# A transformer of five stages: row maxima 1.5 head pairs ahead, GpSimd's split behind the gaps, a recurrent layer with interleaved value blocks, routing with less on VectorE

## Chip, cores and metric

The kernel runs on one core of a Trainium2 chip. The metric is the device time of one execution in microseconds. The engines are TensorE (PE; its weight loads PEld), VectorE (DVE), ScalarE (ACT), GpSimd (POOL) and SyncE (SP), each with its own queue of instructions in a fixed order, tied together by semaphores.

## What is computed

Eight sequences of 1024 tokens, 128 wide, go through an embedding, a recurrent layer, a small step on nibbles, attention, and a mixture of 64 experts. The parts that the change touches:

```python
h = take(weight, x); h = h + rwkv(layernorm(h)); h = h + nibble(layernorm(h))
# rwkv: k, v, r from h and h shifted; wkv scan; x + (sigmoid(r) * wkv) @ Wo
#       kk = relu(fk @ Fk) ** 2 ; kv = kk @ Fv ; x + sigmoid(fr @ Fr) * kv
# attention, 8 heads of 16, up to 5 levels, each on the last one's output:
qkv = x @ w_qkv + b_qkv
attn = softmax(q @ k.T * D ** -0.5); out = attn @ v
entropy = mean(-sum(attn * log(attn))) / log(T)     # a level below 0.8 adds the next
# experts: top 2 of 64 by sigmoid, 256 places each, filled in token order
scores = sigmoid(xf @ gate_w.T); top_scores, top_idx = top_k(scores, 2)
top_scores = 2.5 * top_scores / (top_scores.sum(-1) + 1e-20)
pos = cumsum(one_hot(top_idx))[top_idx] - 1          # a pair's place at its expert
shared = silu(xf @ sw1) * (xf @ sw3) @ sw2
```

## The kernel before

Four stages run one after the other; with these inputs two levels of attention run.

**Recurrent layer** (`stage_rwkv`, 0 to 526 us). A step works on three batches at once: the front part of batch f (normalise, projections, the scan), the back part of b = f - 1 (hidden layer and gate), the end of e = f - 2. On VectorE a step is, in order: normalise (L297), the end's scaling (L386), the back's norm, the exponents' arguments (from L315), the mix (L362, L364), the scan, then the gate (`back_gate`, L371: it waits for `kv_done`, the last of the eight value matmuls), the statistics of the next embedding (`emb_stats`), the residual (L352) and the nibble (L378). TensorE makes four hidden blocks (each 2 matmuls, after ScalarE's relu of the block two before), the receptance gate, and only then the four value blocks.

**Attention** (`stage_attention`, 526 to 2838 us). A level has 32 slots, one for each pair of heads (p = 0 to 3) of each batch, and a slot has 16 steps. In a step TensorE makes three things: scores turned for the exponential (L1352), a unit, that is a tile of scores whose row maxima are wanted (L1314, 4 matmuls), and the products with the values (L1359). ScalarE makes the exponential (L1241), VectorE the unit's maxima (L995, 1.22 us each; a unit has two PSUM buffers, so unit i + 2 waits for the maxima of unit i). The unit at slot s is of pair s + 2. When all 16 of a pair are there, `join_groups` (L1002) joins them, `split_max` (L1014 to L1021, four small VectorE operations with drains between) writes each maximum as three bf16 parts, TensorE turns them ("m", L1321), `copy_max` copies them and a DMA puts them beside q and k. Other uses of the PSUM tile `misc` are placed in a slot by `uses_at`: "x0", "x1" (turning the input), "qa", "qb" (projections of q and k), "t0" to "t7" (token-major projections, placed by `TM_AT`), "p1" and "o0" (outputs). GpSimd does, per slot and in this order, the gaps (L896, after the join), values (L880 to L882), squares (L914 on), the halving of the gaps `room_of` (L889, L906, L908), the `split` of q and k into bf16 parts (L861, L863, L865), and the addition of the output (L872). The split's result goes to DRAM and back (`s_qa<-parts_dram`) before the units of that batch can start. A level begins with a prologue without exponentials in which the units of pairs 0 and 1 are made.

**Routing** (`stage_route`, 2838 to 3141 us). A step has the front part of batch f (residual L1634, norm L1652, turned input, shared expert, L1658 to L1664) and the routing of batch b = f - 1 (scores, reciprocal L1678, top 2, one-hot, a running count over the 8 token tiles L1705, ranks L1825 and L1826, slots L1732), then GpSimd scatters b's rows with 16 indirect DMAs (L1614). The experts and the combination follow and are not touched.

Of the kernel before, what the change touches and what calls it, by code (L numbers as in the profile page):

```python
# [14 lines left out]
P = 128  # L15
# [29 lines left out]
def stage_rwkv(nc, io, H_tok, X_tok, scratch, ident, slot_x, pair_y):  # L45
    with ExitStack() as ctx:
# [27 lines left out]
        exponent = sb("exponent", [P, TPB])  # L74
# [13 lines left out]
        rs = [sb(f"rs{n}", [P, TPB]) for n in range(N_LN)]  # L88
        nmean = [sb(f"nmean{n}", [P, TPB]) for n in range(N_LN)]
        nb = [sb(f"nb{n}", [P, TPB]) for n in range(N_LN)]  # L90
        rs_ln1 = sb("rs_ln1", [P, TPB])
# [78 lines left out]
        with nc.Block() as block:  # L170
# [20 lines left out]
            def _(pool):  # L191
# [9 lines left out]
                def rstd_emb(f):  # L201
                    r, v = rs[LN_EMB], rs_ln1
                    pool.wait_ge(var_ready[LN_EMB], f + 1)
                    pool.tensor_tensor(r[:, :], veps[LN_EMB][:, :], exponent[:, :], ALU.pow)
                    pool.drain()
                    pool.tensor_tensor(v[:, :], mv[LN_EMB][:, :, 1], r[:, :], ALU.mult)
                    pool.drain()
                    pool.tensor_tensor(v[:, :], v[:, :], r[:, :], ALU.mult)
                    pool.drain()
                    pool.tensor_scalar(v[:, :], v[:, :], LN_EPS, None, ALU.add)  # L210
                    pool.drain()
                    pool.tensor_tensor(v[:, :], v[:, :], exponent[:, :], ALU.pow)
                    pool.drain()
                    pool.tensor_tensor(v[:, :], v[:, :], r[:, :], ALU.mult)
                    pool.tensor_tensor(nb[LN_EMB][:, :], nmean[LN_EMB][:, :], r[:, :], ALU.mult).then_inc(rstd_ready[LN_EMB], 1)

                def rstd(n, count):
                    pool.wait_ge(var_ready[n], count)
                    pool.tensor_tensor(rs[n][:, :], veps[n][:, :], exponent[:, :], ALU.pow)
                    pool.drain()  # L220

                def step(f, b, e, emb_next=True):
                    if e is not None:
# [15 lines left out]
                    if b is not None:  # L239
                        rstd(LN_NIB, b + 1)  # L240
                        pool.tensor_tensor(nb[LN_NIB][:, :], nmean[LN_NIB][:, :], rs[LN_NIB][:, :], ALU.mult)
                        pool.tensor_scalar(rs[LN_NIB][:, :], rs[LN_NIB][:, :], 1.0, None,
                                           ALU.add).then_inc(rstd_ready[LN_NIB], 1)
                    if f is not None:

                        pool.tensor_tensor(emb_x2, emb_kept, x2, ALU.add).then_inc(sum_ready, 1)
# [14 lines left out]
            def _(dve):  # L261
# [23 lines left out]
                def ln_stats(n, tile):  # L285
# [7 lines left out]
                    dve.tensor_scalar(veps[n][:, :], mv[n][:, :, 1], LN_EPS, None, ALU.add).then_inc(var_ready[n], 1)  # L293
# [54 lines left out]
                def front_out(f):  # L348

                    dve.wait_ge(x1_ready, f + 1)  # L350
                    dve.wait_ge(wo_done, f + 1)
# [15 lines left out]
                def back_gate(b):  # L367
# [3 lines left out]
                    dve.tensor_tensor(rk[:, :], gateB[:, :], B0[:, :], ALU.mult).then_inc(rk_ready, 1)  # L371
# [18 lines left out]
                def step(f, b, e, emb_next=True):  # L390
                    if f is not None:
                        front_norm(f)
                    if e is not None:
                        end_attention(e)
                    if b is not None:
                        back_norm(b)
                    if f is not None:
# [3 lines left out]
                    if f is not None:  # L401
                        front_wkv(f)
                    if b is not None:
                        back_gate(b)
                    if f is not None:
                        if emb_next:
                            emb_stats(f + 1)
                        front_out(f)
                    if b is not None:
                        back_nibble(b)  # L410
# [11 lines left out]
            def _(act):  # L422
# [15 lines left out]
                def step(f, b, e):  # L438
# [10 lines left out]
                    if e is not None:  # L449
                        act.wait_ge(rstd_ready[LN_ATT], e + 1)  # L450
# [1653 lines left out]
```

## Time and profile before

| | us |
|---|---|
| median of 3 runs | 3377.06 (3373.88 to 3378.42) |
| profiled execution: its own time | 3386.61 |
| profiled execution: span | 3384.8 |
| recurrent layer, 0 to 526 | 526 |
| attention: prologue of level 0, to 620 | 94 |
| level 0, 32 slots, 620 to about 1669 | 1049 |
| level 1, 32 slots, 1769 to about 2816 | 1047 |
| routing, 2838.5 to 3141.4 | 303 |
| experts and combination | 243 |

The profiled execution took 9.6 us more than the median (0.28%). Read the stages separately: over the whole span TensorE is busy 79%, but 95% in the slots of attention and about half in the recurrent layer and in routing, where VectorE leads. In attention a step's time is the distance between the starts of the first L1359 of two steps. "Idle before" and its releaser say what came last.

### The profile page before, as it was taken

To read this page: it belongs to the slowest core of one execution; us is meant where nothing else is said; L and a number is where in the kernel's file an instruction comes from. 1 tells how busy PE (TensorE), PEld (TensorE's weight loads), DVE (VectorE), ACT (ScalarE), POOL (GpSimd) and SP (SyncE) were. 2 spreads that over 40 slices of the span, in tenths; PEclk is the share of its full clock that TensorE was granted. 3 is DMA by queue.
4 is the path that set the end of the run, shared out by engine and by line. 5 is a ranking of instruction groups with operands and counts; after the bars stand their busy time and mean duration, and the time that the engine had idled before them with its cause. 6 is when DMAs were issued, how large, how long until landed. Compare 5 with 4: busy or idle time off the path is not lost. (4 is left out here: it accounts for less than half of the span.)

```text
span 3384.8 us, 57908 instructions
## 1 busy us (share of the span) xinstructions
PE 2671.1 (79%) x17373; PEld 1244.5 (37%) x17373; DVE 2341.4 (69%) x4505; ACT 1627.6 (48%) x2841; POOL 1260.7 (37%) x1940
## 2 busy tenths in 40 slices
PE   2767664999999999999779999999999995553461
PEld 1333321344444444444314444444444442332230
DVE  5888855777777777777367777777777762886224
ACT  2535341456565666565516565666656563331110
POOL 4344413324342433343124333333333321455562
PEclk8878785899999999999959999999999997776675
DMA  1500001011010110110010011010110100000436
GB/s 48 187 6 12 6 0 44 20 50 37 30 48 32 37 45 24 47 39 21 3 57 30 30 48 36 33 48 24 45 39 20 52 8 7 23 11 9 109 93 166
DMA packets 138047, 137.40 MB, mean 41 GB/s; under 512 B 39611, under 2 KB 104153, under 8 KB 137728
## 3 DMA queue, kind: packets, MB, share of 16 engines
q1 hardware_dynamic: 127488, 122.28, 11.2%
q0 software_dynamic: 10240, 11.25, 1.2%
q8 instruction: 154, 2.52, 0.3%
q14 instruction: 165, 1.35, 0.1%
HBM read 79.44 MB, written 63.05 MB: 42 GB/s over the span
## 5 line engine op out<-in xcount | busy, mean ns | idle before, releaser
L1241 ACT ACTIVATE s_pt<-s_scoreT 128x512 f32<-128x512 f32 x2048 | 1110.9, 596 | 760.2 <-PE s_scoreT L1352 607.6
L995 DVE TENSOR_REDUCE s_mg<-s_score 128x32 f32<-128x1024 f32 x1024 | 1242.7, 1222 | 263.7 <-PE s_score L1314 233.9
L1359 PE MATMUL s_psV<-s_pt,s_v_aug 128*64 128x512 f32 x4096 | 1070.9, 597 | 1.3 <-ACT s_oT L1225 0.9
L1314 PE MATMUL s_score<-s_ka,s_qa 96*64 96x512 bf16 x4096 | 652.6, 394 | 62.2 <-DMA s_qa<-parts_dram 38.8
L1352 PE MATMUL s_scoreT<-s_qa,s_ka 99*64 99x512 bf16 x4096 | 650.9, 384 | 49.4 <-ACT s_pt L1241 38.2
L1352 PEld LDWEIGHTS s_scoreT<-s_qa,s_ka 99*64 99x64 bf16 x4096 | 239.6, 109 | 601.5 <-ACT s_pt L1241 419.0
L896 POOL TENSOR_TENSOR s_mg<-s_mg,s_mx 128x512 f32<-128x512 f32 x64 | 67.0, 1047 | 1022.4 <-DVE s_mx L1002 1022.4
L1359 PEld LDWEIGHTS s_psV<-s_pt,s_v_aug 128*64 128x64 f32 x4096 | 301.7, 136 | 175.1 <-ACT s_oT L1225 22.3
L1314 PEld LDWEIGHTS s_score<-s_ka,s_qa 96*64 96x64 bf16 x4096 | 247.1, 111 | 278.1 <-DVE s_mg L995 74.5
L1614 POOL DMA_INDIRECT slot_x<-s_rows,s_slot_b x128 | 127.9, 999 | 118.7 <-DVE s_slot_b L1732 79.4
L1927 POOL DMA_INDIRECT pair_y<-s_ye,s_xe x128 | 125.1, 977 | 72.5 <-issue 37.3
L889 POOL TENSOR_TENSOR s_mg<-s_mg 128x256 f32<-128x256 f32 (+4 forms) x320 | 126.1, 394 | 69.7 <-issue 17.9
L861 POOL TENSOR_TENSOR s_parts<-s_qk,s_parts 128x1024 bf16<-128x1024 f32 x32 | 68.0, 2126 | 156.1 <-ACT s_parts L1221 156.1
L889 POOL TENSOR_TENSOR s_sq<-s_sq 128x256 f32<-128x256 f32 (+3 forms) x256 | 109.7, 429 | 38.1 <-issue 2.6
L1982 DVE TENSOR_TENSOR s_gT<-s_sg,s_psH 128x256 f32<-128x256 f32 x32 | 13.5, 421 | 155.3 <-ACT s_sg L1972 155.3
L1295 PE MATMUL s_misc<-s_w_tm,s_xT 128*64 128x384 f32 x512 | 113.0, 523 | 6.3 <-DVE s_qkv L1030 4.7
L994 DVE TENSOR_REDUCE s_all_low<-s_score 128x1 f32<-128x32 f32 x64 | 12.2, 191 | 150.0 <-PE s_score L1314 150.0
L1030 DVE TENSOR_TENSOR s_qkv<-s_misc,s_b_tm 128x384 f32<-128x384 f32 x128 | 71.1, 555 | 64.6 <-PE s_misc L1295 64.3
L1370 PEld LDWEIGHTS s_misc<-ident,s_oT 128*64 128x64 f32 x2048 | 86.0, 140 | 77.0 <-issue 77.0
L1941 PE MATMUL s_psX<-ident,s_xe 128*128 128x128 f32 x128 | 27.4, 353 | 100.4 <-DMA s_w<-in_w 100.4
L490 PE MATMUL s_psB<-s_fk,s_w_fk 128*128 128x512 f32 x128 | 75.7, 743 | 39.0 <-DVE s_fk L364 22.6
L485 PE MATMUL s_psF<-ident,s_den 128*128 128x128 f32 x64 | 15.7, 427 | 102.8 <-DVE s_den L297 102.8
(267 smaller groups left out, 3353.6 us busy)
## 6 DMA issues: line engine op xcount, KB each, us to landing
parts_dram<-s_parts SPq DMA_DIRECT2D x32, 768.0 KB, 3.3
s_ka<-parts_dram SPq DMA_DIRECT2D x128, 96.0 KB
s_qa<-parts_dram SPq DMA_DIRECT2D x128, 96.0 KB
slot_x<-s_empty SPq DMA_DIRECT2D x16, 516.0 KB, 7.0
s_xe<-slot_x SPq DMA_DIRECT2D x32, 258.0 KB, 2.8
pair_y<-s_empty SPq DMA_DIRECT2D x16, 512.0 KB, 7.0
s_ka<-parts_dram SPq DMA_DIRECT2D x128, 64.0 KB
s_qa<-parts_dram SPq DMA_DIRECT2D x128, 64.0 KB
```

Source lines behind the costliest of these rows:

```text
L490: last = pe.matmul(dst[:, bass.ts(h, HALF)], w, src[:, bass.ts(h, HALF)], start=start, stop=stop)
L889: pool.tensor_tensor(tile[:, :, 0:width], tile[:, :, 0:width], tile[:, :, width:2 * width], ALU.add)
L995: dve.tensor_reduce(mg[s % 2][:, i, :], score[:, i % 2, :, :].rearrange("p b n -> p (b n)").rearrange("p (g n) -> p g n", g=GROUPS), AX.X, ...
L1030: dve.tensor_tensor(qkv[:, j, :], misc[:, 0:3 * D], b_tm[:, :], ALU.add).then_inc(misc_free, 1)
L1241: act.activation(pt[:, h, i % 2, :], scoreT[:, h, :], ACT.Exp, scale=SCALE).then_inc(exp_done, 1)
L1295: last = pe.matmul(misc[c * TILE:(c + 1) * TILE, 0:3 * D], xT[:, bass.ts(2 * j + c, TILE)], w_tm[:, :], start=True, stop=True)
L1314: last = pe.matmul(score[c * TILE:(c + 1) * TILE, i % 2, half, :], qa[r][0:KROWS, h, bass.ts(2 * t + c, TILE)], ka[r][0:KROWS, h, bass.ts( ...
L1352: last = pe.matmul(scoreT[c * TILE:(c + 1) * TILE, h, :], ka[p][:, h, bass.ts(2 * t + c, TILE)], qa[p][:, h, bass.ts(th, HALF)], start=Tru ...
L1359: last = pe.matmul(psV[h * VW:(h + 1) * VW, :], v_aug[p][:, t, h, :], pt[:, h, i % 2, :], start=(t == 0), stop=(t == TPB - 1))
L1370: last = pe.matmul(misc[c * TILE:(c + 1) * TILE, j * 2 * OW:(j + 1) * 2 * OW], oT[:, th, bass.ts(2 * j + c, TILE)], used, start=True, stop ...
L1614: pool.indirect_dma_start(out=slot_x, out_offset=bass.IndirectOffsetOnAxis(ap=slot_b[:, k, j:j + 1], axis=0), in_=rows[k][:, j, :], in_off ...
L1927: pool.indirect_dma_start(out=pair_y, out_offset=bass.IndirectOffsetOnAxis(ap=xe[r][:, u, D:ROW].bitcast(I32), axis=0), in_=ye[r][:, u, :] ...
```

## The change

**Attention.** A unit at slot s and step i is of pair s + 1 in the first eight steps (its last eight tiles) and of pair s + 2 in the last eight. The prologue has 8 units of pair 1 instead of 16. So the wait for pair s + 2's q and k moves from step 0 to step 8; `join_groups` moves from step 1 to step 7, `split_max` from step 3 to step 8, "m" from 8 to 10, "o0" from 10 to 12, ScalarE's `raise_gaps` from 4 to 12. `TM_AT` is rewritten, and `uses_at` with it:

```diff
-TM_AT = {1: {9: 0, 13: 1, 14: 2, 15: 3}, 2: {9: 4, 13: 5}, 3: {4: 6, 6: 7}}
+TM_AT = {1: {13: 0, 15: 1}, 2: {1: 2, 13: 3, 15: 4}, 3: {1: 5, 4: 6, 6: 7}}
+AHEAD = STEPS // 2
...
+def unit_at(s, i):
+    pair, j = (s + 1, i + AHEAD) if i < AHEAD else (s + 2, i - AHEAD)
+    return (pair, j) if pair < SLOTS else None
...
-    if s < SLOTS - 1 and i == 8:
+    if s < SLOTS - 1 and i == 10:
         uses += ["m"]
...
-                        if i == 1 and with_max(s):
-                            join_groups(s + 1)
...
-                        if i == 3 and with_max(s):
+                        if i == AHEAD - 1 and with_max(s):
+                            join_groups(s + 1)
+                        if i == AHEAD and with_max(s):
                             split_max((p + 1) % PAIRS, s + 1)
...
-                        if with_unit(s):
-                            if i % TPB == 0:
-                                pe.wait_ge(qk_in[r][i // TPB], fill(level, s + 2) * (16 * N_QK))
-                            unit(r, i, (g + 2) * STEPS + i)
+                        if unit_at(s, i) is not None:
+                            pair, j = unit_at(s, i)
+                            if j % TPB == 0:
+                                pe.wait_ge(qk_in[pair % PAIRS][j // TPB], fill(level, pair) * (16 * N_QK))
+                            unit(pair % PAIRS, j, (level * SLOTS + pair) * STEPS + j)
```

GpSimd's slot: values, then the output's addition and the next batch's staging, then squares, gaps, split, and last the halving (for p = 3: values, gaps, squares).

**Recurrent layer.** `rstd_emb` raises a tile of 16 columns to the power once, where it raised two tiles of 8 with four small operations between and after; the nibble of a batch moves from the end of its step to the next one, between L297 and the back's norm, and the end's scaling behind that; `emb_stats` moves ahead of `back_gate`. On TensorE:

```diff
-                        for j in range(HID // P):
-                            hidden_block(j, b)
+                        hidden_block(0, b)
+                        hidden_block(1, b)
+                        if f is not None:
+                            pe.wait_ge(gate_ready, f + 1)
+                        for j in range(2):
+                            hidden_block(j + 2, b)
+                            value_block(j, b)
                         pe.wait_ge(relu_out, 4 * b + 3)
                         shifted(B1, TO_FR, hB).then_inc(fr_done, 1)
+                        value_block(2, b)
                         pe.wait_ge(relu_out, 4 * b + 4)
-                        for j in range(HID // P):
-                            last = wide(B0, w_fv[:, j, :], hidden[:, j, :], start=(j == 0), stop=(j == HID // P - 1))
-                        last.then_inc(kv_done, 1)
+                        value_block(3, b).then_inc(kv_done, 1)
```

The value blocks collect in `F1`, from which ScalarE has to have made the front's gate. ScalarE turns the back's norm into `hB` ahead of the end's normalisation.

**Routing.** GpSimd adds the bias to all eight batches ahead of the steps (8 operations), where it did one in each. The norm is made by 8 ScalarE operations that write into the rows to be scattered (three sets of rows and slots). The two reciprocals of VectorE are those of small tiles. The running count becomes eight more matmuls of `rank`:

```diff
-                    dve.tensor_scalar(score[:, :, :], score[:, :, :], 1.0, None, ALU.add)
-                    dve.drain()
-                    dve.reciprocal(score[:, :, :], score[:, :, :])
+                    dve.tensor_scalar(score[:, :, :], score[:, :, :], -1.0, -1.0, ALU.mult, ALU.add)
...
-                    for j in range(TPB):
-                        dve.tensor_tensor(cum[:, j + 1, :], cum[:, j, :], sel[:, j, :], ALU.add)
-                        dve.drain()
...
+                    for j in range(1, TPB):
+                        pe.matmul(ps_rank[:, j * EXPERTS:N_SCORES], ones[:, :], chosen_all[:, 0:N_SCORES - j * EXPERTS],
+                                  start=False, stop=False)
...
+                            last = act.activation(rows[i][0][:, j, 0:D], H_tok[:, f * TPB + j, :], ACT.Identity,
+                                                  bias=nmr[:, j:j + 1], scale=rs[:, j:j + 1])
```

In all listings of the order, names of before and after stand for the same operations at line numbers about 7 or 8 apart.

GpSimd in a slot of attention with p = 1, ahead of the split of q and k; before:

```order
L889 TENSOR_TENSOR s_mg<-s_mg 128x16x4
L889 TENSOR_TENSOR s_mg<-s_mg 128x16x2
L889 TENSOR_TENSOR s_mg<-s_mg 128x16
L906 TENSOR_SCALAR s_bound<-s_mg 128x16
L908 TENSOR_TENSOR s_all_room<-s_all_room,s_bound 128x16
L30 ISA
L861 TENSOR_TENSOR s_parts<-s_qk,s_parts 128x1024
L863 TENSOR_TENSOR s_qk<-s_qk,s_parts 128x1024
L865 TENSOR_TENSOR s_parts<-s_qk,s_parts 128x1024
```

The same place after:

```order
L926 COPY s_kn<-s_sq 128x16
L903 TENSOR_TENSOR s_mg<-s_mg,s_mx 128x512
L906 TENSOR_SCALAR s_all_room<-s_mx 128x16
L30 ISA
L868 TENSOR_TENSOR s_parts<-s_qk,s_parts 128x1024
L870 TENSOR_TENSOR s_qk<-s_qk,s_parts 128x1024
L872 TENSOR_TENSOR s_parts<-s_qk,s_parts 128x1024
L896 TENSOR_TENSOR s_mg<-s_mg 128x16x16
```

Before, the three splits stand behind the halving of the gaps and all squares; now they follow at once on the gap (L903), which waits for the join.

VectorE in a slot, from the maxima that follow the join to the split of the maxima; before (the join stands two rows ahead):

```order
L995 TENSOR_REDUCE s_mg<-s_score 128x32
L1052 TENSOR_REDUCE s_dots<-s_prod 128x4x2
L1054 TENSOR_TENSOR s_dots<-s_dots,s_rz 128x4x2
L1057 COPY s_all_z<-s_zs 128x16
L1059 TENSOR_TENSOR s_all_dot<-s_mx,s_dots 128x16
L990 REGISTER_ALU
L995 TENSOR_REDUCE s_mg<-s_score 128x32
L1014 TENSOR_SCALAR s_mparts<-s_mx 128x16
L1016 SCALAR_TENSOR_TENSOR s_mrest<-s_mx,s_mparts 128x16
L1019 CAST s_mparts<-s_mrest 128x16
L1021 TENSOR_TENSOR s_mparts<-s_mrest,s_mparts 128x16
```

After, with the join (L1010) among them:

```order
L1003 TENSOR_REDUCE s_mg<-s_score 128x32
L1010 TENSOR_REDUCE s_mx<-s_mg 128x16
L1012 TENSOR_TENSOR s_all_low<-s_all_low,s_mx 128x1
L998 ISA
L1002 TENSOR_REDUCE s_all_low<-s_score 128x1
L1003 TENSOR_REDUCE s_mg<-s_score 128x32
L1022 TENSOR_SCALAR s_mparts<-s_mx 128x16
L1024 SCALAR_TENSOR_TENSOR s_mrest<-s_mx,s_mparts 128x16
L1027 CAST s_mparts<-s_mrest 128x16
L1029 TENSOR_TENSOR s_mparts<-s_mrest,s_mparts 128x16
```

Between the join and the split of the maxima stood two units' maxima and the row sums (L1052 to L1059); now it is one unit's maxima with the lowest score (L1002).

VectorE at the end of a step of the recurrent layer; before (L371 is the gate, L287 to L293 the statistics of the next embedding, L352 the residual):

```order
L346 TENSOR_TENSOR s_y<-s_num,s_den 128x1024
L371 TENSOR_TENSOR s_rk<-s_gateB,s_psB 128x1024
L287 BN_STATS s_stats<-s_emb 128x6 x8
L290 BN_AGGR s_mv<-s_stats 128x2 x8
L292 TENSOR_SCALAR s_nmean<-s_mv 128x8
L293 TENSOR_SCALAR s_veps<-s_mv 128x8
L352 TENSOR_TENSOR ACC<-s_x,s_psF 128x1024
L287 BN_STATS s_stats<-ACC 128x6 x8
L290 BN_AGGR s_mv<-s_stats 128x2 x8
L292 TENSOR_SCALAR s_nmean<-s_mv 128x8
L293 TENSOR_SCALAR s_veps<-s_mv 128x8
```

After:

```order
L344 TENSOR_TENSOR s_y<-s_num,s_den 128x1024
L281 BN_STATS s_stats<-s_emb 128x6 x8
L284 BN_AGGR s_mv<-s_stats 128x2 x8
L286 TENSOR_SCALAR s_nmean<-s_mv 128x8
L289 TENSOR_SCALAR s_veps_emb<-s_mv 128x8
L290 TENSOR_SCALAR s_veps_emb<-s_mv 128x8
L371 TENSOR_TENSOR s_rk<-s_gateB,s_psF 128x1024
L352 TENSOR_TENSOR ACC<-s_x,s_psF 128x1024
L281 BN_STATS s_stats<-ACC 128x6 x8
L284 BN_AGGR s_mv<-s_stats 128x2 x8
L286 TENSOR_SCALAR s_nmean<-s_mv 128x8
L290 TENSOR_SCALAR s_veps<-s_mv 128x8
```

The statistics moved ahead of the gate, and behind the residual's statistics the nibble is gone from this step.

## Rows read from the trace of the kernel before

**Rows 1.** The page: its span.
```profile
span 3384.8 us, 57908 instructions
```

**Rows 2.** Four stretches: length, busy by engine, clock, DMA share, GB/s.
```profile
0.00:526.00 526.00, 310.95 (x833) 150.24 (x833) 397.18 (x939) 210.21 (x281) 199.44 (x199) 0.82 0.13 42
620.00:1561.80 941.80, 899.28 (x6680) 407.02 (x6678) 711.61 (x1140) 563.30 (x1049) 340.76 (x636) 0.99 0.10 36
1769.10:2704.30 935.20, 896.97 (x6680) 406.92 (x6678) 711.05 (x1140) 563.32 (x1049) 340.76 (x636) 0.99 0.11 36
2838.50:3141.40 302.90, 140.10 (x592) 100.58 (x592) 205.50 (x658) 86.89 (x89) 148.97 (x155) 0.68 0.05 13
```

**Rows 3.** Three slots of level 0, same view (p of 1, 2, 3).
```profile
789.80:826.99 37.19, 35.33 (x260) 14.83 (x258) 26.90 (x43) 22.77 (x43) 14.07 (x21) 1.00 0.11 38
826.99:860.44 33.45, 32.44 (x243) 13.76 (x241) 25.60 (x41) 20.30 (x38) 14.07 (x21) 1.00 0.15 55
860.44:891.70 31.26, 30.39 (x237) 15.02 (x235) 24.81 (x41) 18.81 (x36) 9.82 (x24) 1.00 0.08 27
```

**Rows 4.** Timeline of TensorE, L1359: start, length, tiles, [idle before].
```profile
815.87 1.02 PE L1359 MATMUL s_psV<-s_pt,s_v_aug 128*64 128x512 f32 x4
...
817.60 1.02 PE L1359 MATMUL s_psV<-s_pt,s_v_aug 128*64 128x512 f32 x4
...
819.97 1.02 PE L1359 MATMUL s_psV<-s_pt,s_v_aug 128*64 128x512 f32 x4
...
857.47 1.02 PE L1359 MATMUL s_psV<-s_pt,s_v_aug 128*64 128x512 f32 x4
...
860.44 1.02 PE L1359 MATMUL s_psV<-s_pt,s_v_aug 128*64 128x512 f32 x4
```

**Rows 5.** TensorE after a wait for a DMA, then the stretch behind it.
```profile
690.44 1.06 PE L1314 MATMUL s_score<-s_ka,s_qa 96*64 96x512 bf16 x4 [3.51 <-DMA s_qa<-parts_dram]
...
690.50:696.00 5.50, 5.50 (x34) 2.73 (x36) 2.22 (x7) 1.09 (x2) 0.00 (x0) 0.50 0.23 80
```

**Rows 6.** Timeline of GpSimd: gaps of slot 4, split of slot 5.
```profile
763.65 1.05 POOL L896 TENSOR_TENSOR s_mg<-s_mg,s_mx 128x512 f32<-128x512 f32 x1 [14.24 <-DVE s_mx L1002]
...
808.02 2.13 POOL L861 TENSOR_TENSOR s_parts<-s_qk,s_parts 128x1024 bf16<-128x1024 f32 x1 [4.60 <-ACT s_parts L1221]
```

**Rows 7.** Timelines of GpSimd, then VectorE, at 900 us.
```profile
900.43 0.61 POOL L915 TENSOR_TENSOR s_sq<-s_v_aug 128x256 f32<-128x256 f32 x1
901.19 1.31 POOL L889 TENSOR_TENSOR s_sq<-s_sq 128x256 f32<-128x256 f32 x2
...
900.58 0.49 DVE L1016 SCALAR_TENSOR_TENSOR s_mrest<-s_mx,s_mparts 128x16 f32<-128x16 f32 x1
901.15 0.18 DVE L1019 CAST s_mparts<-s_mrest 128x16 bf16<-128x16 f32 x1
901.40 0.54 DVE L1021 TENSOR_TENSOR s_mparts<-s_mrest,s_mparts 128x16 bf16<-128x16 f32 x1
```

**Rows 8.** Timeline of VectorE, last maxima ahead of level 0.
```profile
613.59 4.75 DVE L995 TENSOR_REDUCE s_mg<-s_score 128x32 f32<-128x1024 f32 x4
```

**Rows 9.** Waits of VectorE, 0 to 526 us: in all, times, longest.
```profile
DVE s_rk L371 <- PE s_psB L490: 50.4, 8, 21.8
DVE s_pp L315 <- ACT s_ks L448: 23.9, 8, 10.8
...
DVE s_rk L362 <- ACT s_hB L454: 4.5, 1, 4.5
```

**Rows 10.** Timeline of VectorE in one routing step.
```profile
2938.93 1.22 DVE L1634 TENSOR_TENSOR s_h<-s_h,s_psA 128x1024 f32<-128x1024 f32 x1 [3.56 <-PE s_psA L1813]
...
2946.66 3.35 DVE L1678 RECIPROCAL s_score<-s_score 128x512 f32<-128x512 f32 x1 [0.44 <-issue]
...
2958.21 2.06 DVE L1705 TENSOR_TENSOR s_cum<-s_cum,s_sel 128x64 bf16<-128x64 bf16 x8
...
2970.65 1.22 DVE L1634 TENSOR_TENSOR s_h<-s_h,s_psA 128x1024 f32<-128x1024 f32 x1 [2.89 <-PE s_psA L1813]
```

More of the change, by code:

```diff
@@ L497, in hidden_block, with value_block @@
                     wide((B1, B0)[j % 2], w_fk[:, bass.ts(j, P)], fk).then_inc(relu_in, 1)
+                def value_block(j, b):
+                    return wide(F1, w_fv[:, j, :], hidden[:, j, :], start=(j == 0), stop=(j == HID // P - 1))
                 def shifted(dst, k, h):
@@ L925, in slot @@
                     start = projected_at(s)
-                    if with_max(s):
-                        gaps(s + 1, level)
                     if p == 0:
@@ L932, in slot @@
                         values(3)
+                    if s > 0:
+                        add_output((s - 1) % PAIRS, (s - 1) // PAIRS, use(level, s, "p1") + 1)
+                    if p == 0 and not last:
+                        pool.drain()
+                        stage(level, b + 1)
                     if p == 3 and not last:
-                        room_of(s + 1, level)
                         wait_apart(pool, misc_free, use(level, s, "t7") + 1 + BEGIN, preset)
@@ L1477, in stage_route @@
 def stage_route(nc, io, H_tok, ACC, ident, weights, slot_x):
+    ROUNDS = 3
     with ExitStack() as ctx:
@@ L1548, in stage_route @@
         rows_ready = sem("rows_ready")
-        sent = sem("sent")
+        sent = [sem(f"sent{i}") for i in range(ROUNDS)]
         shared_in = sem("shared_in")
@@ L1619, in _ @@
-                residual(0, 0)
-                side_by_side(pool, step)
-                pool.wait_ge(sent, BATCH * ROWS_SENT)
+                for b in range(BATCH):
+                    i = b % ROUNDS
+                    wait_sent(pool, b)
+                    for k in range(TOPK):
+                        pool.iota(rows[i][k][:, :, D].bitcast(I32), pattern=[[P, TPB]], base=k * NT * P + b * SEQ,
+                                  channel_multiplier=1)
+                    pool.drain()
+                    wait_apart(pool, rows_ready, b + 1, preset)
+                    wait_apart(pool, slots_ready, b + 1, preset)
+                    for k in range(TOPK):
+                        for j in range(TPB):
+                            pool.indirect_dma_start(
+                                out=slot_x, out_offset=bass.IndirectOffsetOnAxis(ap=slot_b[i][:, k, j:j + 1], axis=0),
+                                in_=rows[i][k][:, j, :], in_offset=None,
+                                bounds_check=SLOTS_ALL - 1, oob_is_err=False).then_inc(sent[i], 16)
@@ L1623, in _ @@
+                for i in range(ROUNDS):
+                    pool.wait_ge(sent[i], len(range(i, BATCH, ROUNDS)) * ROWS_SENT)
             @block.vector
```

269 lines of the change are left out of this document (119 added, 150 removed).

## The prediction, made before the changed kernel was run

> **What bounds the kernel now.** The span of the page [rows 1] is read by stretches, since each stage has its own limit [rows 2]. In the recurrent layer VectorE leads (397 of 526 us) and TensorE waits; in routing it is VectorE again (206 of 303 us). In 28 of the 32 slots of each level TensorE is busy 95% at a clock of 0.99, so there a wait of TensorE is lost time and little else is. What is lost there is seen in the starts of L1359: an ordinary step takes 1.73 us and one with a token-major projection 2.37 us [rows 4], so such a "t" costs 0.64. The last step of a slot takes 2.97 us [rows 4]: the next slot's exponential waits for this slot's last product. And TensorE waits for the DMA of q and k of pair s + 2 at the start of a batch's units [rows 5], a wait of 1.5 to 3.5 us in one slot of four. A level's 28 slots take 941.8 and 935.2 us, or 134.1 for the four slots of a batch [rows 2]; of one batch, p = 1, 2 and 3 take 37.2, 33.5 and 31.3 [rows 3]. This execution took 3386.6 us, 9.6 more than the median; the differences below are made against it and taken off the median.
>
> **Recurrent layer: -41 us.** VectorE waits 50.4 us ahead of the gate L371, 21.8 of them once, in the last step; the other seven are 28.6 [rows 9]. Moving the next embedding's statistics (2.6 us a step) ahead of the gate fills that wait with work that is needed anyway, and value blocks between the hidden blocks bring the last product forward: in a steady step it now comes 21.8 to 24 us behind the mix, with the four value blocks (7.0 us of TensorE) behind everything, and VectorE will ask 21.2 us behind it. I take it that about 2 us come off the chain, so the wait is gone in all steps but two, where 1 each stays: -26.6. The wait ahead of L315 (about 1 us in each of six steps, out of the 23.9 of [rows 9], the rest at the start) is covered by the nibble now ahead of it: -6. In its place comes a wait for GpSimd's power behind the nibble's statistics: 2.7 us, of which the back's norm covers 2.25: +0.45, six times +2.7. Prologue: GpSimd's chain of two powers and four small operations is 5.8 us, with one power of 1.7 about 2.3: -3.4, and -1.3 in the second step. End: the 4.5 us wait for hB [rows 9] goes, since ScalarE makes hB first and 3.8 us of nibble stand in front, and the last product comes some 1.6 us earlier: -7.3. The sum is -41.9; I take -41. Bounds: if only the statistics cover the wait, -30; if nothing of it stays, -46.
>
> **Routing: -26.5 us.** A step takes 31.7 us [rows 10]. VectorE loses the large reciprocal (3.35), the running count (2.06, and up to 4.8 where GpSimd's bias addition runs beside it), the eight normalisations (2.2), and gains a reduction of 0.7. It then no longer leads: TensorE waited for it, and the residual waited 2.9 to 3.6 us for TensorE [rows 10]. The new chain is residual and statistics 4.4, root and reciprocal 0.9, ScalarE's eight normalisations 3.2 (such eight took 3.2 in the recurrent layer), turning 2.0, copy 1.0, two wide products 5.4, sigmoid 1.0, VectorE's two products 2.5, ranks and slots 4.7, output 1.3, and 1.1 of hand-overs: 27.5. The eight small matmuls of the rank lie ahead of that and cost TensorE about 2 us while it has time. Six steady steps: -4.3 each, -26. The first step pays for GpSimd's eight bias additions of 2.33 us at the start, +2. The tail is 16 indirect DMAs of 1.28 us for each batch and stays a queue of GpSimd; the last rows' wait for free rows (1.3, then 2.7 us) goes: -2.5. Bounds -18 (normalisations on ScalarE one by one behind the exponential, +1.2 a step) and -32.
>
> **Attention: +31 us.** First what goes. With the units 1.5 pairs ahead, the wait for q and k of the next batch comes 8 steps later, by which time they have landed: in the slot with p = 1, 1.6 us in most and 3.5 once. Two of the eight projections now stand in the last step, where TensorE is waiting anyway, as one did: of a batch's eight t, six cost 0.64 where seven did. The 0.8 us stall of p = 0 behind the split of maxima goes. By steps (16 x 1.73, 1.25 for the last, 0.47 each for "p1" and "o0"; where they stand, 0.65 each for x0 and x1, 0.87 each for qa and qb, 0.64 for a t, and 0.6 for ScalarE's copies in step 8) the slots are 29.9, 34.3, 33.5 and 31.8 us, 129.5 instead of 134.1. The prologue has 8 units less in each level at VectorE's pace, 4.75 us for four [rows 8]: -19. The last four slots of a level are 1 us longer in each (units that had ended), +2, and the first starts at a lower clock, +1.
>
> Then what comes. In before the split of q and k on GpSimd (three operations of 2.13 us, 0.14 apart [rows 6]) starts when ScalarE is done, long after the gaps, and VectorE does then only work out of PSUM, which it doesn't slow (the maxima are 1.22 throughout). Now the gaps (1.05 us [rows 6], and 0.2) wait for a join at the end of step 7, and the split stands right behind them. In slot 5 that puts it at about 809.2 us; VectorE's split of the maxima, now in step 8, begins at about 809.3. [rows 7] show what happens to those four small operations beside GpSimd: L1016 takes 0.49 instead of 0.18 and ends with L915 of GpSimd; L1019 slips into the pause and takes 0.18; L1021 is held until the next GpSimd operation has ended. So every second one is held. With operations of 2.13 us, two are: the maxima's parts are ready at 814.0 instead of 810.6. The maxima of the unit behind end at 815.4, and TensorE needs that buffer at 812.7: a stall of 2.75 us, in the slots with p = 1 and p = 2. The p = 3 slot (values first) loses 0.3. And the clock: after the 3.5 us wait TensorE ran 6.8 us at 0.50 [rows 5], that is 1.2 instead of 2.4 GHz; of the eleven waits of 1.5 us or more in the two levels' 28 slots five were followed by such a stretch, of 3.4 us in all but one: both over 3 us, three of nine below. At six in ten and 1.7 us each this adds 2.1 a batch. A batch: 129.5 + 5.5 + 0.3 + 2.1 = 137.4, +3.3 against 134.1, times 14 is +47. With the prologues (-19) and ends (+3): +31.
>
> VectorE's operations with two SBUF inputs that run beside GpSimd's are held to GpSimd's end here [rows 7]. The Trainium skill, "SBUF — State Buffer", section "SBUF: two separate sides", says that the pair of ports that both share is locked for a whole instruction and the other engine fully blocks. By that rule alone each operation that finds GpSimd started waits a full 2.13 us, which gives the third case below; by the row one slips through in each pause, which gives the second hold and no third.
>
> The m rows leave two steps later than before and have some 10 us until the next slot's first scores; such rows landed 1.7 to 4.5 us after their issue, so this wait stays covered, at nothing; if the cover went, it would be 1 to 2 us in two slots of four.
>
> **The rivals.** (B) No collision: GpSimd's split starts after VectorE's or so far ahead that one hold is all (ScalarE's part ready earlier or later by a microsecond is enough; it is ready at 807.9 in slot 5, just when the join is). Then the slots are 129.5 to 130: attention -77, in all -145: 3232 us. For it: the margin is 0.1 us. Against: the gap comes first on the same queue, so both start from the same join. (C) Slower: all three operations of GpSimd hold VectorE, with a stall of 5.0 us in 28 slots (14 batches, two each), each with a drop of the clock (1.7): +113 for attention in place of +31, in all +45: 3422. It decides at 5.1 us per such slot, stall and clock together, where I take 3.8. Against it [rows 7]; for it, that the pause between GpSimd's operations is only 0.14 us. (D) The recurrent layer gains only 30 and routing 18: 3360, still in the same case. (E) Every stall drops the clock: +19, 3359.
>
> **How the numbers follow.** 3377 - 41 - 26.5 + 31 is 3340.5. Chances: the forecast with D and E at its edge, 3305 to 3365, 0.60; B, 3220 to 3300, 0.18; C, over 3384, 0.16; the rest, near no change, 0.06. To leave out no more than two in ten the range goes from B's 3232 to 3390; the likeliest case's own is 3305 to 3365. A difference of 0.2% (6.8 us) is about what a measurement of this kernel can tell from no change: faster than 3370.3 has 0.77, within 0.05, slower than 3383.8 0.18.
>
> **What would show it.** In the profile of the changed kernel: GpSimd's split (L868 to L872) starting within 0.3 us of the split of the maxima (L1022), L1022 and L1027 or their neighbours taking up to 2.2 us, and TensorE idle 2 to 3.5 us ahead of L1314's line in slots with p = 1 and 2, released by the maxima; no wait for `s_qa<-parts_dram` in the slots. If L1022 to L1029 take 0.2 each, B holds; if three are long, C. Prologue: 8 units less. In the recurrent layer, the wait ahead of L371 below 1 us and a step of 52 us instead of 56.6; in routing, a step of 27.5 with the residual no longer late. What would make the total wrong is above all the number of held operations, since one more is worth 28 x 2.3 us.

## The result, and the profile after

| | median of 13 runs, us | lowest to highest |
|---|---|---|
| before | 3379.11 | 3373.88 to 3388.45 |
| changed | 3368.77 | 3363.21 to 3372.96 |

The medians differ by 10.3 us. The ratio is 0.9967, interval 0.9958 to 0.9976, or 11 us faster: a small gain, and less than a third of the 37 us that were forecast. The profiled executions differ by 18.3 us in their spans, since that of before is a long one (its own time is 7.5 us above the median of 13).

The stretches of the changed kernel, as in [rows 2] (length, busy time of the engines, clock, DMA, GB/s): the recurrent layer, then 28 slots of level 0 and 28 of level 1.

```profile
0.00:492.38 492.38, 308.68 (x833) 151.76 (x833) 400.01 (x947) 211.24 (x281) 198.59 (x160) 0.83 0.14 45
575.97:1543.39 967.42, 914.63 (x6679) 390.34 (x6677) 760.14 (x1140) 563.51 (x1050) 335.58 (x627) 0.98 0.10 35
1741.52:2710.05 968.53, 915.78 (x6678) 391.13 (x6676) 760.13 (x1140) 563.50 (x1049) 335.54 (x627) 0.98 0.10 35
```

The recurrent layer is 33.8 us shorter (it ended at 526.2 us). The 28 slots take 967.4 and 968.5 us, where [rows 2] have 941.8 and 935.2: 138.3 a batch instead of 134.1. TensorE's clock is 0.98 there. The three slots that answer to [rows 3], p = 1, 2, 3 of the same batch:

```profile
744.28:782.99 38.71, 35.99 (x252) 14.67 (x250) 28.53 (x41) 22.04 (x42) 14.07 (x21) 0.96 0.08 29
782.99:820.92 37.93, 35.21 (x247) 14.27 (x245) 29.11 (x42) 21.05 (x40) 14.07 (x21) 0.96 0.16 57
820.92:853.57 32.65, 31.41 (x239) 13.42 (x237) 26.50 (x42) 18.76 (x36) 9.79 (x24) 1.00 0.08 26
```

They take 38.7, 37.9 and 32.7 us instead of 37.2, 33.5 and 31.3; the clock of 0.96 in the first two stands against 1.00 in [rows 3]. The reason is seen on VectorE and GpSimd in the slot with p = 1. Their timelines (start, length, operation, tiles, [idle before]), VectorE first:

```profile
763.89 2.00 DVE L1022 TENSOR_SCALAR s_mparts<-s_mx 128x16 bf16<-128x16 f32 x1
765.96 0.17 DVE L1024 SCALAR_TENSOR_TENSOR s_mrest<-s_mx,s_mparts 128x16 f32<-128x16 f32 x1
766.21 1.95 DVE L1027 CAST s_mparts<-s_mrest 128x16 bf16<-128x16 f32 x1
768.23 0.17 DVE L1029 TENSOR_TENSOR s_mparts<-s_mrest,s_mparts 128x16 bf16<-128x16 f32 x1
```

```profile
762.33 1.05 POOL L903 TENSOR_TENSOR s_mg<-s_mg,s_mx 128x512 f32<-128x512 f32 x1 [10.72 <-DVE s_mx L1010]
763.46 0.20 POOL L906 TENSOR_SCALAR s_all_room<-s_mx 128x16 f32<-128x16 f32 x1
763.73 2.13 POOL L868 TENSOR_TENSOR s_parts<-s_qk,s_parts 128x1024 bf16<-128x1024 f32 x1
766.00 2.13 POOL L870 TENSOR_TENSOR s_qk<-s_qk,s_parts 128x1024 f32<-128x1024 f32 x1
768.27 2.13 POOL L872 TENSOR_TENSOR s_parts<-s_qk,s_parts 128x1024 bf16<-128x1024 f32 x1
```

GpSimd's split starts at 763.73, VectorE's split of the maxima at 763.89. L1022 ends 0.03 us after the first operation of GpSimd (765.86), L1024 slips through the pause, L1027 is held to the end of the second, L1029 slips through again. So two of four operations are held, in each of the 28 such slots with p = 1 or 2: L1022 takes 2.0 us instead of 0.17, and L1027 1.95 (in four slots 1.6). L1016 and L1021 were held in the same way beside shorter operations in [rows 7]. In the last four slots of a level GpSimd has no split to make, and there, with p = 1, L1022 takes 0.18. TensorE's timeline shows what that costs:

```profile
765.79 1.02 PE L1367 MATMUL s_psV<-s_pt,s_v_aug 128*64 128x512 f32 x4
768.65 0.22 PE L1329 MATMUL s_misc<-ident_bf,s_mparts 128*48 128x128 bf16 x1 [1.83 <-DVE s_mparts L1029]
...
769.86 0.62 PE L1322 MATMUL s_score<-s_ka,s_qa 96*64 96x512 bf16 x4 [0.47 <-DVE s_mg L1003]
770.31 1.69 PE L1367 MATMUL s_psV<-s_pt,s_v_aug 128*64 128x512 f32 x4
```

TensorE waits 1.83 us for the parts of the maxima, now ahead of their turning (L1329), and 0.47 more ahead of the next unit. From one L1367 to the next it is 4.52 us, 2.79 more than the ordinary 1.73; 2.30 of that is idle time. TensorE's waits in 1000 us of level 0 (in all, times, longest) have no DMA among them any more:

```profile
PE s_misc L1329 <- DVE s_mparts L1029: 25.5, 14, 1.8
PE s_scoreT L1360 <- ACT s_pt L1249: 12.2, 16, 0.8
PE s_score L1322 <- DVE s_mg L1003: 9.1, 21, 0.5
```

The prologue goes at the pace of [rows 8] and has 8 units less; level 0's first slot starts 83.6 us after the recurrent layer's end instead of 93.8, and between the two levels' last and first slots 111.3 us lie instead of 121.1.

In the recurrent layer VectorE's waits, against [rows 9]:

```profile
DVE s_rk L371 <- PE s_psF L485: 21.9, 2, 20.1
DVE s_pp L313 <- ACT s_ks L448: 15.6, 2, 9.6
DVE s_bb L328 <- ACT s_e2b L459: 9.6, 6, 1.6
```

The gate's waits are down to two (one of 20.1 in the last step), the wait for hB is gone, and one is new: 1.6 us ahead of L328 in each of six steps, for an exponential. A step takes 53.3 us, where the forecast had 52 for 56.6.

In routing, two residuals in a row and what stands between, against [rows 10]:

```profile
2938.99 1.22 DVE L1634 TENSOR_TENSOR H_tok<-H_tok,s_psA 128x1024 f32<-128x1024 f32 x1
...
2945.11 0.43 DVE L1671 TENSOR_SCALAR s_score<-s_score 128x512 f32<-128x512 f32 x1 [1.22 <-ACT s_score L1761]
...
2957.94 1.22 DVE L1653 TENSOR_TENSOR s_gT<-s_sg,s_psA 128x1024 f32<-128x1024 f32 x1 [6.26 <-ACT s_sg L1775]
...
2966.56 1.22 DVE L1634 TENSOR_TENSOR H_tok<-H_tok,s_psA 128x1024 f32<-128x1024 f32 x1
```

A step takes 27.6 us instead of 31.7 (27.3 to 27.8 in the last five, where before had 31.5 to 33.0), and the residual no longer waits for TensorE. From the last slot's end to the end of the kernel it is 24.7 us less.

### The profile page after: what moved, and what is told of

It is laid out like the page before. It is cut to its first block and busy times, and to the rows that moved or that the text cites. A ratio compares the mean times of both kernels' runs of the same rounds, so it can differ in the third digit from the quotient of the medians.

```text
span 3366.5 us, 57789 instructions
## 1 busy us (share of the span) xinstructions
PE 2673.4 (79%) x17422; PEld 1199.4 (36%) x17429; DVE 2383.4 (71%) x4399; ACT 1645.5 (49%) x2897; POOL 1257.5 (37%) x1900
## 5 line engine op out<-in xcount | busy, mean ns | idle before, releaser
L1367 PE MATMUL s_psV<-s_pt,s_v_aug 128*64 128x512 f32 x4096 | 1077.4, 603 | 1.1 <-ACT s_oT L1233 0.9
L1360 PEld LDWEIGHTS s_scoreT<-s_qa,s_ka 99*64 99x64 bf16 x4096 | 230.4, 110 | 606.0 <-ACT s_pt L1249 457.6
L1367 PEld LDWEIGHTS s_psV<-s_pt,s_v_aug 128*64 128x64 f32 x4096 | 291.7, 138 | 192.7 <-ACT s_oT L1233 21.8
L1322 PEld LDWEIGHTS s_score<-s_ka,s_qa 96*64 96x64 bf16 x4096 | 234.5, 112 | 260.3 <-DVE s_mg L1003 75.9
L879 POOL TENSOR_TENSOR ACC<-ACC,X_tok 128x256 f32<-128x256 f32 x64 | 46.5, 726 | 496.7 <-DVE X_tok L1052 496.7
L903 POOL TENSOR_TENSOR s_mg<-s_mg,s_mx 128x512 f32<-128x512 f32 x64 | 67.0, 1047 | 438.9 <-DVE s_mx L1010 438.9
L887 POOL COPY s_v_aug<-s_qkv 128x256 f32<-128x256 f32 x64 | 25.6, 400 | 292.1 <-DVE s_qkv L1038 170.2
L212 POOL TENSOR_TENSOR s_rs<-s_veps,s_exponent 128x8 f32<-128x8 f32 x24 | 52.3, 2181 | 130.5 <-DVE s_veps L290 130.5
```

The costliest lines, as they stand in the source:

```text
L1322: last = pe.matmul(score[c * TILE:(c + 1) * TILE, i % 2, half, :], qa[r][0:KROWS, h, bass.ts(2 * t + c, TILE)], ka[r][0:KROWS, h, bass.ts( ...
L1360: last = pe.matmul(scoreT[c * TILE:(c + 1) * TILE, h, :], ka[p][:, h, bass.ts(2 * t + c, TILE)], qa[p][:, h, bass.ts(th, HALF)], start=Tru ...
L1367: last = pe.matmul(psV[h * VW:(h + 1) * VW, :], v_aug[p][:, t, h, :], pt[:, h, i % 2, :], start=(t == 0), stop=(t == TPB - 1))
```

## The experiments

Each ratio is against runs of before on the same chip, with its 95% interval in brackets; its median there was 3380.6 to 3382.5 us.

**Is it the hold, and is it GpSimd's split?** The first experiment keeps every step of the change and lets GpSimd's split start after VectorE's:

```diff
                     if start is not None:
+                        if with_max(s):
+                            wait_apart(pool, m_ready, level * SLOTS + s + 2, preset)
                         split(level * PROJECTIONS + (start // 2 + 1))
```

> The changed kernel, with one wait more: GpSimd begins its split of q and k only when VectorE's split of the maxima is done. Theory H (held operations): the slots with p = 1 and 2 lose 3.5 to 4.4 us each because two of VectorE's four small operations are held for 2.1 us each by GpSimd's split, and the turning of the maxima then waits. Then these slots fall from 37.0 to 38.7 and 37.6 to 37.9 us to 34.3 and 33.5, the half-speed stretches of TensorE in level 0 go, a batch takes 130.4 us instead of 138.2, and the whole is 14 x 7.8 = 109 us faster: about 3260 us, 0.965 of before. Rival L (too little time): the join in step 7 and the turning in step 10 leave VectorE and TensorE too little time whatever GpSimd does; then TensorE still waits 1.8 us ahead of the turning in step 10 and the total stays at 3369 (0.997).

Measured: 3260.0 us, 0.9638 (0.9618 to 0.9658). The slots with p = 1 and 2 take 34.3 and 33.5 us, no stretch at half speed begins in the slots of either level, and TensorE never waits ahead of the turning. The same place, VectorE then GpSimd:

```profile
758.86 0.17 DVE L1024 TENSOR_SCALAR s_mparts<-s_mx 128x16 bf16<-128x16 f32 x1
759.11 0.18 DVE L1026 SCALAR_TENSOR_TENSOR s_mrest<-s_mx,s_mparts 128x16 f32<-128x16 f32 x1
759.36 0.18 DVE L1029 CAST s_mparts<-s_mrest 128x16 bf16<-128x16 f32 x1
759.61 0.17 DVE L1031 TENSOR_TENSOR s_mparts<-s_mrest,s_mparts 128x16 bf16<-128x16 f32 x1
```

```profile
757.29 1.05 POOL L903 TENSOR_TENSOR s_mg<-s_mg,s_mx 128x512 f32<-128x512 f32 x1 [10.45 <-DVE s_mx L1012]
758.42 0.20 POOL L906 TENSOR_SCALAR s_all_room<-s_mx 128x16 f32<-128x16 f32 x1
760.07 2.13 POOL L868 TENSOR_TENSOR s_parts<-s_qk,s_parts 128x1024 bf16<-128x1024 f32 x1 [1.45 <-DVE s_mparts L1031]
```

The four operations take 0.17 or 0.18 us each, and GpSimd, 1.45 us later, is in nobody's way. Rival L has fallen: the steps of the change leave enough time. One wait more on GpSimd is worth 109 us of 3369.

The second experiment keeps the collision and shortens what holds:

```diff
-                    pool.tensor_tensor(parts[:, 1, :], qk32[:, :], parts[:, 0, :], ALU.subtract)
-                    pool.drain()
+                    for half in range(2):
+                        cols = bass.ts(half, HALF)
+                        pool.tensor_tensor(parts[:, 1, cols], qk32[:, cols], parts[:, 0, cols], ALU.subtract)
+                        pool.drain()
...
```

> The changed kernel, with each of the three operations of GpSimd's split made as two of 512 columns with a drain between, so six of about 1.1 us with pauses. Theory H, by which every second of VectorE's small operations slips through in a pause: again two are held, each for 1.1 us at most, so the parts of the maxima are ready 2.1 us earlier, TensorE's wait of 1.84 us ahead of the turning is gone or below 0.3, and the slots with p = 1 and 2 take 34.3 to 34.8 and 33.5 to 34.0: about 3263 to 3275 us, 0.967. If VectorE were held until all of GpSimd's split is over (6.9 us with the new pauses), nothing would be gained: 3369 or a little more. By rival L nothing changes either.

Measured: 3284.8 us, 0.9712 (0.9694 to 0.9731).

```profile
760.01 1.02 DVE L1030 TENSOR_SCALAR s_mparts<-s_mx 128x16 bf16<-128x16 f32 x1
761.10 0.17 DVE L1032 SCALAR_TENSOR_TENSOR s_mrest<-s_mx,s_mparts 128x16 f32<-128x16 f32 x1
761.35 0.99 DVE L1035 CAST s_mparts<-s_mrest 128x16 bf16<-128x16 f32 x1
762.42 0.18 DVE L1037 TENSOR_TENSOR s_mparts<-s_mrest,s_mparts 128x16 bf16<-128x16 f32 x1
```

Again two are held and two slip through, now for 1.02 and 0.99 us. The turning's wait is gone. The slots take 35.1 and 34.3, 0.8 more than without a hold (I had expected at most 0.5), so the total is 10 us above my upper figure; that VectorE is held until all of GpSimd's split is over is refuted, and so is L once more.

The slots with p = 3 take 32.7 us where I had 32.1. There GpSimd's squares stand behind the gaps, and two of them follow each other without a pause (839.25 to 840.43 in this slot of the changed kernel). Three of VectorE's four operations are held:

```profile
839.32 0.57 DVE L1022 TENSOR_SCALAR s_mparts<-s_mx 128x16 bf16<-128x16 f32 x1
839.97 0.50 DVE L1024 SCALAR_TENSOR_TENSOR s_mrest<-s_mx,s_mparts 128x16 f32<-128x16 f32 x1
...
840.78 0.54 DVE L1029 TENSOR_TENSOR s_mparts<-s_mrest,s_mparts 128x16 bf16<-128x16 f32 x1
```

The third experiment has the late split again, and lets these squares wait for VectorE's split of the maxima too:

```diff
                     if with_max(s):
                         gaps(s + 1, level)
+                        if p > 0:
+                            wait_apart(pool, m_ready, level * SLOTS + s + 2, preset)
```

> As the run with the late split, and in the slots with p = 3 also GpSimd's squares wait for VectorE's split of the maxima. Theory: the 0.86 us that these slots lose in step 10 (32.7 us instead of 31.8; I had 32.1) is the same hold, by GpSimd's gap (1.05 us) and squares (0.6 each); the gap stays in front, so the loss falls to 0.3 or less: 14 x 0.6 to 0.86 = 8 to 12 us, 3248 to 3252 us, 0.961. Rival: it comes of three projections and the join in steps 1 to 7, VectorE's load, and stays: 3260, 0.964.

Measured: 3251.1 us, 0.9613 (0.9597 to 0.9629), the slots with p = 3 at 31.9 us, so that loss too was a hold. By time alone this run is not clearly apart from the late split (0.9618 to 0.9658); the slots are. A batch without any hold takes 129.7 us.

**What each part is worth.** The changed kernel with before's attention stage:

```diff
-AHEAD = STEPS // 2
...
-def unit_at(s, i):
```

> The changed kernel with the attention stage of before; recurrent layer and routing as changed. By the two profiles the recurrent layer is 33.8 us shorter and the stretch behind attention 24.7: if these are the change's and attention costs 41 to 48 us, this kernel takes 3379 - 58 = 3321 us, 0.983 of before, with four slots of a batch at 134.1 again. Rival: part of what the two profiles differ by is the spread of single runs (the profiled run of before lies 7.5 us above its median), then 3328 or more.

Measured: 3316.2 us, 0.9811 (0.9791 to 0.9832), 64 us less than before on the same chip (57 to 71 by the interval, so the 58 of the profiles are in it, and the rival's 3328 is out). Its first 31 slots took 1018 and 1020 us, in the profile before 1028 and 1021. And the changed attention stage alone, in the kernel before:

```diff
+AHEAD = STEPS // 2
...
+def unit_at(s, i):
```

> The kernel before with the changed attention stage alone. By the profiles the change makes attention 40 us longer, by the medians with and without it 52 (3368.8 against 3316.2). Theory: 52 is right and 12 of it is the long draw of the profile before: 3430 us, 1.015 of before, with the prologues 20 us shorter and 30.0, 37.9, 37.7 and 32.6 us for the slots. If the stages are not independent, a total off 3420 to 3436 shows it.

Measured: 3431.0 us, 1.0144 (1.0127 to 1.0161): attention costs 48.5 us, within 43 to 54, where the medians with and without it gave 52 and the two profiles 40. The slots are 30.0, 37.9, 38.0 and 32.7. Routing alone, in the kernel before:

```diff
-                    dve.reciprocal(score[:, :, :], score[:, :, :])
...
+                    for j in range(1, TPB):
+                        pe.matmul(ps_rank[:, j * EXPERTS:N_SCORES], ones[:, :], chosen_all[:, 0:N_SCORES - j * EXPERTS],
+                                  start=False, stop=False)
```

> The kernel before with the changed routing stage alone. The stretch behind the last slot is 24.7 us shorter in the profile of the changed kernel, where I had 26.5: 3356 us, 0.993 of before. With the run of the old attention (64 us less than before) this leaves 34 to 40 us to the recurrent layer. If routing alone brings 20 or less, the steps that I took at 27.5 us are near 29.

Measured: 3361.1 us, 0.9934 (0.9918 to 0.9951): 17 to 28 us, and the 24.7 us of the profiles lie inside. The kernel before itself, once more:

> The kernel before, unchanged, profiled once more. The profiled run of before, against which I made my sum, lies 7.5 us above the median of 13 runs; the run with the old attention stage took 1018 and 1020 us for the first 31 slots of its two levels, that profiled run 1028 and 1021. Theory: attention before varies by some 10 us from run to run, with its waits for DMA and the stretches at half speed behind them, and the first profile was a long draw: this one shows 1016 to 1022 us in each level. If it shows 1028 again, the difference lies in the other stages.

Measured: a ratio of 1.0005 (0.9995 to 1.0016). This profile has a span of 3381.2, 3.6 us less than the first; its levels take 1023 and 1024 us. So I was wrong on the size of the spread: neither level shows 1016 to 1022, and the two levels together are only 2 us shorter than in the first profile. With the runs that carry the old attention (2037 and 2042 us for both levels) four profiles of the same stage spread over 12 us. The waits for DMA differ between them: the slots with p = 1 average 37.8, 37.6, 37.5 and 37.2. The recurrent layer of before varies too: it ended at 526.2 us in the first profile and at 527.6 in this one, and at 527.0 to 530.2 in the three experiments that leave it as it was.

**The recurrent layer.** The new wait, by an exchange on ScalarE:

```diff
-                    if e is not None:
-                        act.wait_ge(rstd_ready[LN_ATT], e + 1)
-                        normalize(LN_ATT, lambda j: X_tok[:, e * TPB + j, :], lambda j: H_tok[:, e * TPB + j, :])
                     if f is not None:
                         for k, buf in enumerate((e1b, e2b, ratio)):
                             act.wait_ge(arg_ready, 3 * f + k + 1)
                             act.activation(buf[:, :], buf[:, :], ACT.Exp).then_inc(exp_ready, 1)
+                    if e is not None:
+                        act.wait_ge(rstd_ready[LN_ATT], e + 1)
+                        normalize(LN_ATT, lambda j: X_tok[:, e * TPB + j, :], lambda j: H_tok[:, e * TPB + j, :])
```

> The changed kernel; in the recurrent layer ScalarE makes the three exponentials ahead of the end's normalisation (eight operations, 3.2 us), which stood in front of them. Theory: the wait of VectorE ahead of L328 (1.6 us in each of six steps), which I had not foreseen, is this normalisation, made late because the end's scaling is now behind the nibble and the back's norm. It goes, a step takes 51.7 us instead of 53.3, and the total is 9.6 us less: 3359, 0.994 of before. Rival: the gate, which TensorE's first value block now waits for, comes later by the same 3.2 us, the last value product slips, and the wait ahead of L371 comes back: 3369, no change.

Measured: 3366.3 us, 0.9956 (0.9940 to 0.9971), an interval that overlaps the changed kernel's. In the profile the layer ends at 486.3 us instead of 492.4, and the wait ahead of L328 is gone. So the cause of that wait is shown, but only 6.1 of the 9.6 us come out:

```profile
DVE s_rk L371 <- PE s_psF L486: 22.9, 2, 20.2
...
DVE ACC L352 <- PE s_psF L533: 4.8, 7, 1.3
```

Before the exchange L352 waited 1.9 us in two steps, now 4.8 in seven: VectorE comes earlier, and the output projection of TensorE, behind the last value block, is next. With the value blocks behind all hidden ones:

```diff
-                        for j in range(2):
-                            hidden_block(j + 2, b)
-                            value_block(j, b)
...
+                        for j in range(HID // P):
+                            last = wide(B0, w_fv[:, j, :], hidden[:, j, :], start=(j == 0), stop=(j == HID // P - 1))
+                        last.then_inc(kv_done, 1)
```

> The changed kernel, with the recurrent layer's value blocks again behind all hidden blocks and the gate (collected in B0); the statistics stay ahead of VectorE's gate. It tells what covers the wait ahead of L371 (28.6 us before, in seven steps). If the statistics of 2.6 us do it alone, 0.7 to 2.8 us of wait return per step: the recurrent layer takes 8 to 14 us more, 3377 to 3383 us, 0.999 to 1.001 of before. If the interleaving does nothing beyond them: 3369, 0.997, with no wait ahead of L371 in the middle steps.

Measured: 3375.6 us, 0.9974 (0.9964 to 0.9984), not to be told from the changed kernel by time. By the profile the layer takes 6.4 us more.

```profile
DVE s_rk L371 <- PE s_psB L485: 24.3, 2, 21.7
...
DVE s_bb L328 <- ACT s_e2b L459: 9.6, 6, 1.6
```

The gate waits in two steps only, with the old order too. The statistics (2.6 us) and the new wait ahead of L328 (1.6) together are 4.2 us, beside a gate's wait that had been 3.0 to 5.4. A part of that wait may only have moved to L328; this is not shown, since no run has the old order without the wait ahead of L328.

**A version that beats both.** The last step of a slot takes 2.97 us [rows 4] to 3.02 in both kernels (more in before's slots with p = 1, which wait there for the DMA). ScalarE waits in it for a product that didn't read its buffer. In the kernel before, the edit is one line:

```diff
-                        act.wait_ge(pv_done, g * STEPS + max(i - 1, 0) + BEGIN)
+                        act.wait_ge(pv_done, g * STEPS + (i - 1 if s > 0 else max(i - 1, 0)) + BEGIN)
```

> The kernel before, with that same wait alone moved from the last product to the last but one. Theory: each slot without a DMA wait in its last step (three of four) loses 1.1 to 1.25 us of it, the one with p = 1 nothing or 0.6: about 60 us in 62 slots, 3320 us, 0.982. It says how much of the loss in a slot's last step I counted rightly as idle time into which the change could lay a projection. Rival: no change, 3380.

Measured: 3338.6 us, 0.9875 (0.9851 to 0.9898), 43 us less. The slots with p = 0, 2 and 3 get 1.2 us shorter each, but those with p = 1 go from 37.8 to 38.1: they come earlier and wait longer for the same DMA, which I had left out. The last version is the changed kernel with this edit and three from above (the split and the squares behind VectorE's split, the exponentials first):

> A version of my own: the changed kernel, with GpSimd's split (p = 1, 2) and its squares (p = 3) waiting for VectorE's split of the maxima, with the exponentials of the recurrent layer ahead of the end's normalisation, and with ScalarE's first exponential of a slot waiting for the previous slot's last product but one, as it does within a slot (its buffer was read by that one), where it waited for the last one. Theory: the 1.25 us that every slot loses in its last step is that wait. Without it the slots are 28.7, 33.7, 32.9 and 30.6 us (a projection in step 15 is no longer hidden), a batch 125.9 instead of 130.4, 16 x 4.5 = 72 us less than the run with the late split alone; with 6 us of the recurrent layer about 3182 us, 0.941 of before. Rival: the copy of the slot's output, which ScalarE makes between the first two exponentials and TensorE's next product waits for, takes the place of the wait; then a slot's last step stays near 3 us or the next slot's first grows by 1.2, and the total is 3240 (0.958).

Measured: 3187.2 us, 0.9422 (0.9407 to 0.9438). The slots are 28.7, 33.7, 32.9 and 30.7 us as expected. Four of them (p = 0 to 3; length, busy time, clock):

```profile
699.55:728.29 28.74, 28.74 (x228) 14.04 (x227) 24.70 (x39) 18.86 (x36) 10.79 (x25) 1.00 0.09 29
728.29:761.97 33.68, 33.48 (x251) 16.27 (x251) 25.00 (x41) 22.45 (x42) 14.10 (x21) 1.00 0.07 27
761.97:794.90 32.93, 32.73 (x248) 17.50 (x245) 25.61 (x43) 21.25 (x40) 14.09 (x21) 1.00 0.20 72
794.90:825.58 30.68, 30.68 (x240) 17.43 (x236) 25.48 (x43) 18.64 (x36) 9.78 (x24) 1.00 0.09 28
```

TensorE is busy for all of two of these slots and all but 0.2 us of the other two, at a clock of 1.00. Here the change's units 1.5 pairs ahead pay: the slot with p = 1, which took 38.1 us with its DMA wait in the kernel before with the same edit, takes 33.7.

## Why the prediction was wrong

The direction, the range (3232 to 3390) and the mechanism in attention held; the size didn't: 10 to 11 us for 37. Two terms failed: attention's, which was mis-sized, and the recurrent layer's, which left out a wait. By steps:

- **Attention, collision.** Right in time, kind and price. Forecast: split at 809.2 against maxima at 809.3, two of four held, a stall of 2.75. Measured: 0.16 us apart, two held, 2.79. The instruction that waits was another: 1.83 us of the wait stand ahead of the turning and 0.47 ahead of a unit. Rivals B (no hold, or one) and C (all three of GpSimd's operations hold) fell. The forecast named VectorE's operations with two SBUF inputs as those that are held; that was too narrow, as the two held here, L1022 and L1027, read one SBUF tile each. The Trainium skill ("SBUF — State Buffer", section "SBUF: two separate sides") has the shared ports locked for a whole instruction. The 2.00 us of L1022 agree; for the count of holds the pause decides, in which one operation got through each time, with 2.1 us instructions and with 1.1. Where two squares follow without a pause (p = 3), two operations in a row were held.
- **Attention, size: mis-sized.** I had +31; the two profiles give +40 and the stage alone +48.5 us. The gains were sized well: without holds a batch takes 129.7 us, where I had 129.5. With them it was 137.4 by my sum and is 138.3 (138.7 in the run of the stage alone). Terms: I gave the squares of p = 3 0.3 us for a hold that was worth 0.8. Of TensorE's 28 waits of 1.6 or 1.8 us in the two levels 21 were followed by 3.4 us at the lower level of the clock, three in four where I had six in ten. And the slots before cost less than the profile that I measured from: 133.3 to 133.9 a batch in three others, as the waits for DMA varied. The 0.9 to 1.3 us over my sum and the 0.2 to 0.8 under my 134.1 look small beside a slot, but they stand against a difference of 4 us, and come 14 times.
- **Recurrent layer: a missed term.** -41 forecast, -33.8 by the two profiles; against the ends of before's layer in the other profiles it is 35 to 38. I followed VectorE's and TensorE's queues past the moved nibble and end scaling, but not ScalarE's: the end's normalisation waits for that scaling, stands ahead of the exponentials, and so delays L328 by 1.6 us in each of six steps (9.6). The exchange on ScalarE showed it and gave 6.1 us back. A second term was mis-sized: I took the one power of 16 columns at the 1.7 us of 8, and it takes 2.94, so VectorE's first wait for it fell from 6.0 to 4.2 us and not to 2.6. What I credited to the value blocks wasn't needed for the gate's wait in the middle steps; they are worth 6.4 us in all.
- **Routing.** -26.5 forecast, -24.7 by the profile and 17 to 28 by the time: steps of 27.5 forecast, 27.3 to 27.8 measured. The total is nearer than its terms. Before's steps alternate between some 31.5 and 33.0 us, and I took one of the short ones, so the last five steps brought 4.9 us each and not 4.3, and the two ahead of them 1.1 in all. The 2.5 us that I expected behind the last residual can't be seen (316.8 us from it to the end before, 317.8 after, and other profiles spread over 4 us), nor can the loss of 2 us ahead of the first.
- **The baseline.** 3377.06 was the median of 3 runs; 13 runs say 3379. Of the 28 us between 3340.5 and 3368.8 two are this.

In the sum a gain of 58 us in two stages stood against a loss in the third, so errors of 7 us in a term of 41 and of 9 to 17 in one of 31 took most of what the result lacks.

## What to carry to other kernels

When a step of one queue is moved, ask what stands beside it in time on GpSimd: of four small VectorE operations between SBUF tiles two cost the rest of GpSimd's instruction here, not their own length, and a wait that delays GpSimd by 1.5 us may give back 2.8 us on the path each time. Follow every engine's queue past a moved step, ScalarE's too, until the first instruction that somebody waits for. And where a forecast is a difference of large gains and losses, give it the range of the terms, not of the sum.

## What was not expected of the hardware

Ten of TensorE's fourteen waits ahead of the turning in level 0 (one of 1.6 us, the others of 1.8) were followed by 3.4 us at a granted clock of 0.5, in a regular pattern: behind the wait of all seven slots with p = 2 (from 668.1 us on), and of three of seven with p = 1, every second one (from 770.5). In level 1 it was eleven of fourteen. One such stretch:

```profile
770.50:773.90 3.40, 3.40 (x14) 1.19 (x12) 1.91 (x4) 1.39 (x3) 2.14 (x6) 0.50 0.04 7
```

In before, of nine waits of 1.5 to 2.3 us three were, and in the profile taken once more five of nine, so the share varies from run to run. With the waits gone, no such stretch begins in the slots of either level. And two queues that hang on the same semaphore keep their distance: in all 28 slots with p = 1 and 2 that have a split, L1022 and L1027 were held and L1024 and L1029 were not, and L1022 started 0.15 to 0.17 us after L868 each time.
